# Row transfers in two bands of partitions, kept turned weights, and columns spread by stride-0 stationary operands in a two-layer graph network

**Trace summary.** One profiled execution on the slowest core, in us unless ns is written; L12 is line 12 of the kernel. 1 busy time (PEld: TensorE's weight loads), 2 busy tenths in 40 slices (PEclk: granted clock), 3 DMA queues, 4 the chain that ended last, 5 costly groups with the idle time before them and its releaser, 6 DMA issues.

```text
span 650.7 us, 7872 instructions
## 1 busy us (share of the span) xinstructions
PE 566.4 (87%) x2833; PEld 463.6 (71%) x2833; DVE 460.1 (71%) x1005; ACT 397.8 (61%) x574; POOL 20.0 (3%) x39
## 2 busy tenths in 40 slices
PE   5677787499999499999999999999999999999630
PEld 2333453289999378888888788888888889999630
DVE  6899998877876478869986799868787640202390
ACT  0345755657666988688777787787863446253450
POOL 1000000000000000000000000000000102020100
PEclk9766966689999989999999999999999999999975
DMA  4200000520000700000000000000002200000013
GB/s 149 86 1 0 2 2 1 214 79 1 1 1 1 289 2 1 0 1 2 1 1 1 0 2 1 0 2 2 0 1 64 65 2 1 1 1 0 1 43 114
DMA packets 10667, 18.41 MB, mean 28 GB/s; under 512 B 2324, under 2 KB 4542, under 8 KB 10627
## 3 DMA queue, kind: packets, MB, share of 16 engines
q1 hardware_dynamic: 10627, 17.89, 7.9%
HBM read 15.33 MB, written 2.56 MB: 27 GB/s over the span
## 4 chain that ended last, share of the span: by engine, by line
PE 65%; DVE 15%; issue 8%; DMA 4%; ACT 3%; POOL 1%; SPq 0%; POOLq 0%; ACTq 0%; DVEq 0%
PE ps L1567 13%; PE ps L1569 13%; PE ps L1568 13%; PE ps L1542 5%; DMA x_f<-in_x 4%; PE ps L1532 3%; PE ps L1534 3%; DVE oh_key L1004 3%; PE ps L1533 3%; DVE oh_src L998 2%; PE ps L1602 2%; PE ps L1603 2%; DVE covered L437 2%; DVE weighed L993 2%; PE ps L1424 2%
## 5 line engine op out<-in xcount | busy, mean ns | idle before, releaser
L1567 PE MATMUL ps<-wh,bh 128*125 128x512 f32 x360 | 149.1, 414 | 10.3 <-DVE wl L1215 7.5
L1569 PE MATMUL ps<-wh,bl 128*125 128x512 f32 x360 | 142.8, 397 | 0.0
L1568 PE MATMUL ps<-wl,bh 128*125 128x512 f32 x360 | 142.4, 396 | 0.0
L1215 DVE TENSOR_TENSOR wl<-ps,wh 128x512 fp32r<-128x512 f32 x72 | 49.5, 688 | 51.2 <-ACT wh L779 51.0
L779 ACT ACTIVATE wh<-ps 128x512 fp32r<-128x512 f32 x72 | 43.0, 598 | 69.1 <-PE ps L1569 67.5
L1567 PEld LDWEIGHTS ps<-wh,bh 128*125 128x125 f32 x360 | 67.5, 187 | 24.5 <-DVE wl L1215 7.9
L1424 PE MATMUL ps<-oh_key,oh_src 125*128 125x230 f16 (+24 forms) x315 | 65.3, 314 | 22.4 <-DVE oh_key L1004 21.4
L1569 PEld LDWEIGHTS ps<-wh,bl 128*125 128x125 f32 x360 | 67.2, 187 | 17.1
L1568 PEld LDWEIGHTS ps<-wl,bh 128*125 128x125 f32 x360 | 67.4, 187 | 13.5
L1424 PEld LDWEIGHTS ps<-oh_key,oh_src 125*128 125x128 f16 x315 | 27.4, 112 | 56.7 <-DVE oh_key L1004 47.0
L1220 DVE TENSOR_TENSOR bl<-duo,bh 128x1250 fp32r<-128x1250 f32 x36 | 52.4, 1455 | 1.8 <-ACT bh L787 1.8
(11 more groups left out here) (173 smaller groups left out, 1038.2 us busy)
## 6 DMA issues: line engine op xcount, KB each, us to landing
raw<-in_L_gnn_spline_w SPq DMA_DIRECT2D x4, 2048.0 KB, 10.5
x_f<-in_x SPq DMA_DIRECT2D x1, 2500.0 KB
out<-x_f SPq DMA_DIRECT2D x2, 750.0 KB
w_st<-in_L_gnn_W SPq DMA_DIRECT2D x1, 1024.0 KB, 6.0
base<-in_L_gnn_base_w SPq DMA_DIRECT2D x4, 256.0 KB, 11.5
w1f<-in_L_gnn_W SPq DMA_DIRECT2D x1, 1024.0 KB, 5.2
w2f<-in_L_gnn_W SPq DMA_DIRECT2D x1, 1024.0 KB, 5.2
out<-x_f SPq DMA_DIRECT2D x2, 500.0 KB
```

The source lines that it names most:

```text
L1567: pe.matmul(o, high, wh[q % 2][:, :], start=start, stop=False)
L1568: pe.matmul(o, high, wl[q % 2][:, :], start=False, stop=False)
L1569: last = pe.matmul(o, low, wh[q % 2][:, :], start=False, stop=stop)
```

**Starting point.**

- median of 3 runs: 651.88 us
- profiled execution: its time, its span: 652.48 us, 650.7 us
- busy: PE, DVE, ACT: 87%, 71%, 61%
- 40 to 125 us: PE, DVE, ACT busy of 85 us; granted clock: 63.53, 81.64, 48.13; 0.74
- 320 to 368 us: PE, DVE, ACT busy of 48 us; granted clock: 48.00, 35.99, 35.20; 1.00
- chain that ended last, by engine: PE 65%, DVE 15%, issue 8%, DMA 4%, ACT 3%
- the four turns of a weight in that chain (L1542): 5%

**Task.**

```python
s = HW @ a[:512, 0]; t = HW @ a[512:, 0]              # HW = h @ W
e = leaky_relu(s[row] + t[col], 0.2)
ex = exp(e - segment_max(e, row)[row])
att = ex / segment_sum(ex, row)[row]
agg = segment_sum(att[:, None] * h[col], row)
out = silu(agg) @ base_w.T + einsum('nip,oip->no', b_splines(agg), spline_w)   # 8 splines
x = layernorm(x + out)
g = segment_sum(x[src], dst) + x
g = relu(g @ W1 + b1) @ W2 + b2
x = layernorm(x + batchnorm(g) * gamma + beta + x)
```

**Change tried.**

1. x is loaded, and the result stored, in two transfers each: partitions 0 to 111 and 112 to 124.
2. In the first half of the spline layer, VectorE copies 26 of the 36 turned weights (from step 10 on) from PSUM to SBUF, into raw weight buffers that are no longer needed. The second half takes those 26 from there, and TensorE turns only 10 (feature block 0 and two SiLU weights), whose raw weights are loaded a second time. The second half has another order of steps.
3. Where a column of values becomes a row on all partitions, VectorE built a diagonal matrix and TensorE multiplied it by ones. Now TensorE takes the column, with stride 0, as the stationary operand against the identity, 125 (or 128) columns at a time.
4. Around the softmax rows, the row of the first four tiles is spread and finished before the last two tiles' largest values are found, and three subtractions for x come after it.

```diff
@@ -51,17 +51,27 @@
 EPS = 1e-5
+BANDS = ((0, 112), (112, P))
 HALF = J // 2
 HW = HALF * P
 STEPS = FT * (NS + 1)
 SILU = -1
 PAIRS = NS // 2
-DUO_ORDER = [(it, k) for first in (0, 2)
-             for it, k in [(first, SILU)] + [(first + i, k) for i in range(2) for k in range(PAIRS)]]
-DUOS = len(DUO_ORDER)
+IT_ORDER = (0, 1, 2, 3, 1, 2, 3, 0)
+DUO_ORDER = ([(0, SILU)] + [(it, k) for it in (0, 1) for k in range(PAIRS)] +
+             [(2, SILU)] + [(it, k) for it in (2, 3) for k in range(PAIRS)] +
+             [(2, SILU)] + [(it, k) for it in (1, 2, 3) for k in range(PAIRS)] +
+             [(0, SILU)] + [(0, k) for k in range(PAIRS)])
+DUOS = len(DUO_ORDER) // 2
 STEP_ORDER = [s for it, k in DUO_ORDER
               for s in ([(it, SILU), (it + 1, SILU)] if k == SILU else [(it, k), (it, k + PAIRS)])]
+FIRST_KEPT = 2 + NS
+KEPT = STEPS - FIRST_KEPT
+TURNED = tuple(range(STEPS)) + tuple(range(STEPS + KEPT, 2 * STEPS))
 CODES = J * BW * CB
@@ -454,11 +462,9 @@
-        def diagonal(dve, diag, col, p, tiles):
-            eye = ident[0:p, 0:p].rearrange("p (o c) -> p o c", o=1).broadcast_to([p, tiles, p])
-            val = col.rearrange("p (t o) -> p t o", o=1).broadcast_to([p, tiles, p])
-            return dve.tensor_tensor(diag, eye, val, ALU.mult)
+        def spread(pe, out, column, rows):
+            return pe.matmul(out, column.broadcast_to([rows, P]), ident[0:rows, 0:rows], start=True, stop=True)
@@ -490,26 +496,42 @@
         def is_silu(d):
-            return DUO_ORDER[d % DUOS][1] == SILU
+            return DUO_ORDER[d][1] == SILU
         def pair_of(d):
-            return d // DUOS * FT * PAIRS + sum(k != SILU for _, k in DUO_ORDER[:d % DUOS])
+            return sum(k != SILU for _, k in DUO_ORDER[:d])
         def centre_of(d):
-            return float(DUO_ORDER[d % DUOS][1] + PAIRS)
+            return float(DUO_ORDER[d][1] + PAIRS)
         def weight_of(q):
-            it, c = STEP_ORDER[q % STEPS]
+            it, c = STEP_ORDER[q]
             if c == SILU:
                 return bases[it][:, :, :]
-            return raws[it].rearrange("p t (i c) -> p c t i", c=NS)[:, c, :, :]
+            return raws[3 if q >= STEPS else it].rearrange("p t (i c) -> p c t i", c=NS)[:, c, :, :]
+        def kept_weight(q):
+            if q >= STEPS:
+                q = STEP_ORDER.index(STEP_ORDER[q])
+            it, c = STEP_ORDER[q]
+            if c == SILU:
+                return bases[it - 2][:, :, :].rearrange("p t i -> p (t i)")
+            return raws[it - 1].rearrange("p t (c i) -> p (t c) i", i=F)[:, c, :]
+        def is_turned(q):
+            return q in TURNED
+        def turned_count(q):
+            return sum(t <= q for t in TURNED)
         def turned_weight(q):
-            return ps[:, 5 + q % 2, :]
+            return ps[:, 5 + q % 2, :] if is_turned(q) else kept_weight(q)
@@ -529,7 +551,9 @@
             sp.dma_start(a_row[:, :], a0.rearrange("n o -> o n")).then_inc(a_in, 16)
-            sp.dma_start(x_f[:, :, :], x.rearrange("(j p) f -> p j f", p=P)).then_inc(x_in, 16)
+            xv = x.rearrange("(j p) f -> p j f", p=P)
+            for lo, hi in BANDS:
+                sp.dma_start(x_f[lo:hi, :, :], xv[lo:hi, :, :]).then_inc(x_in, 16)
             for i, v in enumerate((b1, b2, gamma, beta)):
@@ -551,6 +576,11 @@
+            sp.wait_ge(w_turned, STEPS)
+            sp.dma_start(raws[3][:, :, :], sw[:, :, 0:1024]).then_inc(reload_in, 16)
+            sp.wait_ge(w_lo, STEPS + 2)
+            for it in range(2):
+                sp.dma_start(bases[it][:, :, :], bw[:, :, it * 128:(it + 1) * 128]).then_inc(reload_in, 16)
             sp.wait_ge(cubed, 2 * FT * PAIRS)
@@ -560,8 +590,9 @@
                     sp.wait_ge(last_ready, 1)
-                sp.dma_start(ov[:, lo:hi, :], x_f[:, lo:hi, :]).then_inc(stored, 16)
-            sp.wait_ge(stored, 16 * len(OUT_GROUPS))
+                for p, e in BANDS:
+                    sp.dma_start(ov[p:e, lo:hi, :], x_f[p:e, lo:hi, :]).then_inc(stored, 16)
+            sp.wait_ge(stored, 16 * len(OUT_GROUPS) * len(BANDS))
@@ -693,8 +724,8 @@
+            take_largest(0)
             take_last(0)
-            take_largest(0)
             take_last(1)
@@ -774,13 +805,16 @@
             def weight_high(q):
-                act.wait_ge(w_turned, q + 1)
+                if is_turned(q):
+                    act.wait_ge(w_turned, turned_count(q))
+                else:
+                    act.wait_ge(w_kept, KEPT)
                 at_least(act, step_used, q - 1)
                 act.activation(wh[q % 2][:, :], turned_weight(q), ACT.Copy).then_inc(w_hi, 1)
             def basis_high(d):
                 if is_silu(d):
-                    act.wait_ge(silu_ready, d // DUOS * FT // 2 + DUO_ORDER[d % DUOS][0] // 2 + 1)
+                    act.wait_ge(silu_ready, sum(k == SILU for _, k in DUO_ORDER[:d + 1]))
                 else:
@@ -788,7 +822,7 @@
                 act.wait_ge(x1_ready, j + 1)
-                act.wait_ge(w_turned, SPLIT_AT if j < HALF else Q)
+                act.wait_ge(w_lo, SPLIT_AT if j < HALF else Q)
                 act.activation(x1_high(j), x_f[:, j, :], ACT.Copy).then_inc(x1_hi, 1)
@@ -1011,21 +1045,14 @@
                     weight_sum(k - WEIGH_AT)
-                if k == WEIGH_AT + 2 * FT:
-                    dve.wait_ge(wa_ready, 2 * FT)
-                    for i in range(2):
-                        diagonal(dve, dga[:, i, :, :], wa[:, i, :], 128, FT).then_inc(dga_ready, 1)
                 if SUM_AT <= k < SUM_AT + 4 * J and (k - SUM_AT) % 2 == 0:
                     node_sum((k - SUM_AT) // 2)
                 if k == 10:
                     dve.wait_ge(viol_sum, 1)
                     dve.tensor_scalar(flag[:, :], ps[0:1, 3, 0:1], 1.0, None, ALU.min).then_inc(flag_ready, 1)
-                if k == T_ROW_AT[0] - 2:
-                    dve.wait_ge(st_ready, 2 * J)
-                    diagonal(dve, dgn[:, :, :], st[:, 1, :], P, J).then_inc(dgn_ready, 1)
-                if k == S_ROW_AT[0] - 2:
-                    dve.wait_ge(side_ready, side("t_row", len(ROUNDS) - 1) + 1)
-                    diagonal(dve, dgn[:, :, :], st[:, 0, :], P, J).then_inc(dgn_ready, 1)
+                if k == SUM_AT + 2 * J:
+                    dve.wait_ge(st_ready, J)
+                    dve.tensor_scalar(tl[:, :], st[:, 1, :], SLOPE, None, ALU.mult).then_inc(slopes, 1)
                 for g, (at, apart) in enumerate(LARGEST_AT):
@@ -1085,21 +1112,10 @@
                 dve.tensor_tensor(mx[:, lo:hi], mx[:, lo:hi], st[:, 0, lo:hi], ALU.add).then_inc(mx_step, 1)
-                dve.wait_ge(mx_step, 2 * r + 2)
-                if r == 0:
-                    dve.wait_ge(side_ready, side("s_row", len(ROUNDS) - 1) + 1)
-                diagonal(dve, dgn[:, lo:hi, :], mx[:, lo:hi], P, hi - lo).then_inc(zm_step, 1)
-            largest_z(0)
-            largest_z(1)
-            largest_z(2)
             def x_low_part(j):
                 dve.wait_ge(x_hi_ready, j + 1)
                 dve.tensor_tensor(xl(j), x_f[:, j, :], xh(j).bitcast(F32), ALU.subtract).then_inc(x_lo_ready, 1)
-            for j in range(EARLY_X):
-                x_low_part(j)
@@ -1114,6 +1130,11 @@
+            largest_z(0)
+            largest_z(1)
+            softmax_rows(0)
+            largest_z(2)
             def merge(q):
@@ -1169,8 +1190,8 @@
-            dve.tensor_scalar(tl[:, :], st[:, 1, :], SLOPE, None, ALU.mult).then_inc(slopes, 1)
-            softmax_rows(0)
+            for j in range(EARLY_X):
+                x_low_part(j)
             pipeline(CH * J, (2, merge), (1, low_part), (2, weigh),
@@ -1214,6 +1235,11 @@
                                   ALU.subtract).then_inc(w_lo, 1)
+            def keep_weight(q):
+                if FIRST_KEPT <= q < STEPS:
+                    dve.tensor_copy(kept_weight(q), turned_weight(q)).then_inc(w_kept, 1)
@@ -1264,8 +1290,9 @@
             pipeline(2 * DUOS, (0, first_half_added), (0, lambda d: weight_low(2 * d + 1)), (2, cube),
-                     (1, skip_first(basis_low)), (2, fold),
+                     (0, lambda d: keep_weight(2 * d + 1)), (1, skip_first(basis_low)), (2, fold),
                      (0, lambda d: weight_low(2 * d + 2) if d < 2 * DUOS - 1 else None), (2, part_pair),
+                     (0, lambda d: keep_weight(2 * d + 2)),
                      (0, lambda d: between_steps(2 * d)), (6, next_position),
@@ -1394,18 +1421,17 @@
                 side_free("w", i)
-                pe.wait_ge(dga_ready, i + 1)
-                pe.matmul(ps[0:P, side_bank("w", i), :], ones[:, 0:P],
-                          dga[:, i, :, :].rearrange("p t c -> p (t c)"), start=True, stop=True)\
-                  .then_inc(side_ready, 1)
-            def spread_round(name, r):
-                lo, hi = ROUNDS[r]
+                pe.wait_ge(wa_ready, (i + 1) * FT)
+                for t in range(FT):
```

(73 more changed lines are left out.)

**Forecast.** VectorE was taken to bound the start, TensorE both halves of the spline layer, and transfer the stores at the end. Gains of 8 + 7 + 9 = 24 us gave 628 us, range 620 to 637.

**Effect.** Faster: a run takes 3.9% less time than it did.

The changed kernel took 627.16 us (median of 4 runs, 626.07 to 628.0) against 652.18 us for the kernel before in the same runs. The ratio is 0.9614, 95% interval 0.9595 to 0.9633, so 3.9% or 25 us less. The profiled execution took 626.07 us, with a span of 624.2 us.

The account below looks back on a forecast made before the run.

Parts of the forecast that it names:

- the start: Start to first exponentials: less VectorE work and a faster load of x shorten the kernel by 8 us.
- the spline layer: Spline layer: 26 turns fewer in the second half, less crowding and copy overflow, net gain 7 us.
- the stores: End of kernel: at the faster transfer rate, 23 us from first issue to end become some 13; gain 9 us.
- Turned weights: Spline layer, second half: TensorE has no idle time, so 26 turns at 0.44 us, 11.5 us, can go.
- the crowded second half: Spline layer, 400 to 440 us: VectorE and ScalarE, busy 32 of 40 us, would have to fit into some 35.
- 3 us of overflow: Spline layer, first half: 26 copies of an estimated 0.6 us come to a busy VectorE; some 3 us lost.
- The rival: Spline layer: each copy stalls TensorE 0.6 us, second half gives nothing, small bands eat stores' gain: 660 us; slower given 0.03.
- the diagonals: Start, VectorE: two of 1.37 us go, two for the weights (1.3 together), three behind the maxima (1.8).
- the faster load: Start: load of x is on the chain for 26.03 us, mostly over other VectorE work; 2 us counted.
- the three subtractions: Start: 1.80 us of subtractions, and the wait for them, no longer stand ahead of the softmax rows.

**Why the prediction was right, and where a step of it missed.**

The forecast was 628 us with a range of 620 to 637, and 627.16 us was measured. Its sum was 8 us from the start, 7 from the spline layer, 9 from the stores. The traces show 6.9, 8.0 and 11.5 (26.5 between the two profiled spans, 25 between the medians). All three stretches gave what they were forecast to give within 1.0 to 2.5 us. One term was too large and two too small, so it is partly luck that the total came within 1 us.

**The main cause.** Nearly two thirds of the gain come from the partition count of the transfers. With 112 and 13 partitions replaced by 115 and 10 and the rest of the changed kernel kept, still two transfers each, the time was 643.46 us instead of 627.16, 15.7 us by the ratios to the kernel before. With only the stores of the kernel before cut into 112 and 13 the time fell by 11.3 us, to 641.19. The end of the kernel was nothing but transfer: 16.0 us from the last issue to the end, with the 16 DMA engines used 0.28 to 0.33 of the time, against 3.9 us and 0.65 to 0.75 after.

**Stores, 9 us forecast.** The mechanism was right and the size too small. The rate was taken from loads of 128 partitions (2048 KB in 10.5 us, landing delay included), some 13 us for the whole result. It took 11.5 us from first issue to end, and before 23.0.

**Turned weights, 11.5 us less 4.5 forecast.** The mechanism was right: TensorE was the bound of both halves, so a missing turn is worth nearly its time. With all 36 weights turned again and the copies still made (each turn waiting only for the copies from its own PSUM bank), the kernel took 637.29 us, 9.6 more than the changed kernel, and its trace is 9.5 us longer in the second half; 26 turns of 0.44 us are 11.4. So 1.9 us are missing, where the forecast left some 1.5 for the crowded second half. They are most likely lost where VectorE has become the bound, which no run tested by itself: it is busy 24.3 of 25 us in the first part of the second half, and the chain of waits runs through it for 28 us. The copies were charged with 3 us of overflow. They cost 2.0: the time from the second turn to the first matmul of the second half is 133.1 us in the kernel before and in the changed kernel without copies, and 135.1 in the changed kernel and in the one with copies and all weights turned. Leaving out both the copies and the gain from them gave 635.53 us, 7.9 over the changed kernel. VectorE had stood idle for 51 us ahead of its subtractions for the weights, until ScalarE, itself waiting for TensorE, had made the high part; the copies fill such waits. The rival, in which each copy stalls TensorE for its own 0.6 us, would have shown 15.6 us.

**Start, 8 us forecast: here a step failed.** Right were the diagonals. VectorE was busy 81.64 of the 85 us from 40 to 125, where the counts are summed, and the kernel before without diagonals took 4.0 us less. Right, too, was the faster load, counted at 2 us. It is worth more in the changed kernel, some 4.4 us (15.7 less 11.3), because the shorter work in front of it would have left VectorE to wait: 3.64 us with the diagonals gone and the load slow, and 3.96 us with bands of 115 and 10, against 1.53 before. Wrong was the step that the three subtractions of 1.80 us no longer stand ahead of the softmax rows and that this, with the wait for them, shortens the path. They stood on the path only as long as the diagonals did: in the kernel before, the first spread row was there at 119.8 us, and VectorE began on it at 122.3, behind the diagonals and the subtractions. With the diagonals gone and the old order kept, VectorE finished the subtractions at 118.6 us and the first spread row arrived at 118.8: they filled a wait for TensorE and ScalarE. Moving them opened that wait, 1.81 us of idle VectorE in the changed kernel. And the next step waits elsewhere: ScalarE has the row of the last two tiles to fetch ahead of its first exponential, and VectorE now finds that row's largest values only after it has finished the row of the first four. From the last penalties to the first matmul of the aggregation the changed kernel takes 14.40 us, and the old order without diagonals 13.58: so this part of the change cost 0.8 us there (no run has it alone, but what else differs between the two kernels, loads, stores and the spline layer, lies outside this stretch), where it was forecast to gain, and 0.4 of it came back in the aggregation.

**What to carry to other kernels.**

For a transfer at the very end, look at the time from its last issue to the end of the kernel and at the share of the 16 DMA engines in that stretch. Here the share was 0.28 to 0.33 with nothing else running. Then try another partition count for the large transfer, with the remainder cut off: with 112 and 13 in place of 125, 23.0 us became 11.5 for the same 2500 KB, and with 115 and 10 nothing was gained.

Where an engine is the bound, move work from it to one that waits in the same stretch: 15.6 us of copies cost 2.0 and bought 9.5. But check the receiver's busy time in each stretch after it, as the bound moves to it.

Moving an operation later on its own engine gains only if it delays something where it stands. Ask for each part of a change whether another part has already made it a filler of a wait, and which instruction of the other engines the path waits for then.

**What the runs showed of the hardware.**

The cut of a transfer at 115 or at 112 partitions, three partitions apart, decided between 99 to 118 GB/s and 201 to 242 GB/s for the stores. The small rest of 13 partitions, twice 78 and twice 52 KB, did not eat up the gain: the stores alone in two bands brought 11.3 us.

A turn of four 128x128 blocks costs TensorE 0.44 us among matmuls, and a copy of the 128x512 result from PSUM to SBUF costs VectorE 0.60 us to the next instruction, with 0.68 us shown as its duration. ScalarE and VectorE read the kept weight from SBUF in 0.62 and 0.69 us, as long as from PSUM (0.60 and 0.69).

Spreading a column of 125 values by a stride-0 stationary operand instead of a diagonal gave TensorE no visible price in the counting loop, where it waits for VectorE: from the first node sum to the last penalties the loop took 84.65 us before and 81.70 without the diagonals, and the two diagonals in it were 2.74. Behind the maxima 20 such matmuls took 3.90 us in the old order.

The first steps of the spline layer took 6.8 to 8.2 us in different traces, at a granted clock of 0.85 to 0.70 in its first 10 us, while the 133 or 135 us behind them repeated within 0.04. A small difference between two kernels is read better from such a stretch than from the whole time.
